# Local attention layers on eight cores: the weighing products from 64x64 tiles to 128x64, with a new order of the step

## The chip, the cores and the metric

The kernel runs on the eight cores of one Trainium2 chip. Each core takes one of eight sequences of 512 tokens with 128 features, and no core needs another's data. The metric is the device time in microseconds (us) of the slowest core. PE is TensorE (the matmul engine), DVE is VectorE, ACT is ScalarE, POOL is GpSimd; SP issues most of the DMAs.

## What is computed

A gated delta net over the sequence (12 heads), and behind it a stack of six layers, each of local attention and a gated feed-forward part. The change touches the attention of this stack. Cut to it:

```python
for i in range(DEPTH):                                   # 6
    x = attn_layer(shift_tokens(x), Wqkv[i], q_scale[i], k_scale[i], Wo[i]) + x
    x = ffn_layer(shift_tokens(x), ln_g[i], ln_b[i], W1[i], b1[i], W2[i], b2[i]) + x

# attn_layer, 16 heads of 64, windows of 32 tokens
q, k = l2norm(q) * qs, l2norm(k) * ksc                   # l2norm: t / max(|t|, 1e-12)
q, k = rotary(q), rotary(k)
sim = einsum('bhwie,bhwje->bhwij', bq, bk2) * 8          # 32 queries x 64 keys (window before, own window)
attn = softmax(where(mask, -max, sim), -1)
out = einsum('bhwij,bhwje->bhwie', attn, bv2)            # the weighing
return out @ Wo

# ffn_layer
xn = layernorm(x) * g + bln
a, gate = split(xn @ W1 + b1)
return a * gelu(gate) @ W2 + b2
```

## The kernel before, in words

The first part of the program (delta_pe and its neighbours, up to about 340 us) is the delta net, untouched by the change. Then come the layers. A core cuts its 512 tokens into four blocks of 128 (BLK), and six layers of four blocks make 24 steps k (NSTEP). All is float32. Features lie on partitions where x is projected; queries, scores and probabilities have tokens on partitions.

What one step k does, by the names of its functions (each is a few instructions with the waits it needs; `run(k)` skips it outside 0 to 23):

- PE `project_rows(k, 0)` and `(k, 1)`: q rows and k rows of the block, two products of 512 columns each. They wait for `v_fin` of k - 4, the same block a layer earlier. `project_values`: v for even and odd heads.
- ACT `square_rows` and DVE `sum_squares`, `floor_stat`, then ACT `guess_stat` and DVE `refine_stat`: one over the norm. DVE `cosine`, `sine`, POOL `add_rope`, `normalise`: the rotary part, times one over the norm.
- PE `turn_qk(k, 0)` (q) and `(k, 1)` (k): eight transposes each; ACT `copy_q`, `copy_k` take them to SBUF. ACT `copy_v` takes v to SBUF, and SP's `spread_v` (lines 1017 to 1031) copies it with eight or ten DMAs of SBUF to SBUF into V2, where for each of four windows w and each head pair hp the 64 keys of the even head lie on partitions 0 to 63 and those of the odd head on 64 to 127.
- PE `scores`: for each of eight head pairs, four windows and two heads a product with 64 rows (the head's features), 32 weight columns (queries) and 64 moving columns (keys). DVE `add_mask`, `maximum`, POOL `subtract`, ACT `exp_scores`, DVE `sum_exp`, `inverse_sum`, POOL `normalise_p`: the softmax.
- PE `turn_p`: eight transposes of the probabilities, ACT `copy_p` takes them to PT, where the keys of the even head lie on partitions 0 to 63 and those of the odd one on 64 to 127.
- PE `weigh`: 64 products with 64 rows (keys), 64 weight columns (the head's value features, from V2) and 32 moving columns (queries, from PT). Four neighbours use the four 64x64 quarters of the array: the row half goes by the head's parity `par`, the column half by the pair's parity z. ACT `copy_out` takes the result to OH, PE `project_out` sums over eight groups of 128 features, DVE `add_attention` adds x.
- The feed-forward part: PE `centre_x`, ACT `square_x`, DVE `sum_x`, ACT `guess_x`, DVE `refine_x`, ACT `norm_x`, PE `turn_x`, ACT `scale_x`, PE `gates` and `up`, ACT `gelus` (with a table load ahead of it and one behind), DVE `gate`, PE `down`, DVE `finish`, which signals `v_fin`.

The steps are pipelined: each engine runs a loop over n, and its body is a list written out by hand, in which every function has its own lag (`scores(e, n - 1)`: while n is projected, n - 1 is scored). Each engine works strictly through its list, and semaphores tie the lists together. Before, PE's list is: turn k (n-1), down (n-4), project_out (n-3), rows 1 (n), centre_x (n-3), values (n-1), rows 0 (n), turn q (n-1), turn_x (n-3), turn_p (n-2), gates (n-3), up (n-3), scores (n-1), weigh (n-2). So scores and weigh stand side by side at the end of the body.

PSUM has eight banks, used in pairs: pair 0 to 2 are shared by rows, transposes, values, scores, turned probabilities and weighed values (the constants ROWS, TURNED, ...; line 933), the two banks of pair 3 by the products of the feed-forward part. The list in brackets behind a function names whose reading must be over before its bank is written again.

`mm` at line 169 issues every product, `turn` at line 179 every transpose. Lines of the page for the rest: 1192 square_rows, 1199 copy_q, 1207 copy_k, 1215 copy_v, 1220 exp_scores, 1227 copy_p, 1234 copy_out, 1298 cosine, 1309 sine, 1316 sum_squares, 1323 floor_stat, 1335 add_mask, 1384 gate; 1280 and 1287 the table loads around gelus (1285), 1434 add_rope, 1441 normalise.

## Time and profile before

| | us |
|---|---|
| time, median of 3 runs | 859.67 |
| lowest and highest of them | 842.88, 903.36 |
| the profiled execution | 845.49 |
| its span on the slowest core (core 6) | 843.7 |
| spans of the eight cores | 826.7 to 843.7 |
| PE busy | 743.1 (88% of the span) |
| DVE, ACT, POOL busy | 536.0, 481.1, 469.6 |

The profile records one execution. The busy shares are means over two stages that are made differently, so what a change in the layers is worth has to be read from windows that hold the layers alone. In the trace a float32 product shows as two records of PE, each with its own weight load (PEld), and a transpose as one; "x128" behind a group counts records. "idle before" is the time for which the engine stood still ahead of the instructions of a group, with what ended it; "issue" there means that the profile shows nothing that was waited for.

### The profile page before, as it was taken

What the parts mean: (1) busy time and instruction counts of PE and PEld (TensorE: products, weight loads), DVE (VectorE), ACT (ScalarE), POOL (GpSimd) and SP (SyncE); (2) the same over time, 40 slices, a digit from 0 to 9 for tenths busy, and PEclk for the clock granted to TensorE, in tenths of its full rate; (3) what the DMA queues carried; (4) which work ended last, traced back from release to release, by engine and by line L of the source; (5) the groups of instructions that cost most, each with busy time, mean ns of one, the idle gap of its engine ahead of it and who ended that gap; (6) DMA issues with size and microseconds to landing.
All of it is one profiled execution on the core that took longest, in us unless ns stands there. A gap on an engine that the chain in (4) does not pass through costs nothing.

```text
span 843.7 us, 29796 instructions; the slowest of 8 cores (826.7 to 843.7 us)
## 1 busy us (share of the span) xinstructions
PE 743.1 (88%) x12566; PEld 590.5 (70%) x12566; DVE 536.0 (64%) x1087; ACT 481.1 (57%) x890; POOL 469.6 (56%) x449
## 2 busy tenths in 40 slices
PE   4789999999999998579898898989998998999866
PEld 3468888888888886245676676766677776777655
DVE  2474466666655423457786878687767788777742
ACT  2654455555554322335675776667666677676645
POOL 1374367655556312168765767686667668675620
PEclk9865799999999999779998999999989999999987
DMA  8500000000000000032433243232424243311220
GB/s 201 159 2 2 2 3 3 3 3 3 3 3 2 2 3 1 0 99 76 104 79 114 77 105 108 72 101 53 124 52 102 65 137 81 98 47 51 52 58 9
DMA packets 42814, 47.61 MB, mean 56 GB/s; under 512 B 16954, under 2 KB 28344, under 8 KB 41912
## 3 DMA queue, kind: packets, MB, share of 16 engines
q1 hardware_dynamic: 41480, 44.12, 19.7%
q8 instruction: 100, 1.64, 0.8%
q10 hardware_dynamic: 1200, 1.57, 0.6%
q14 instruction: 34, 0.28, 0.1%
HBM read 21.03 MB, written 0.26 MB: 25 GB/s over the span
## 4 chain that ended last, share of the span: by engine, by line
PE 77%; DVE 8%; issue 7%; ACT 4%; POOL 3%; DMA 1%; DVEq 0%; SPq 0%; ACTq 0%; POOLq 0%
PE banks L169 64%; PE banks L179 13%; DVE arena L1298 2%; DVE arena L1309 1%; ACT arena L1192 1%; DVE arena L1316 1%; DMA arena<-in_xT 1%; DVE arena L744 1%; DVE arena L261 1%; POOL arena L1441 1%; DVE arena L263 1%; DVE arena L1348 1%; POOL arena L1434 1%; POOL arena L849 0%; POOL arena L1452 0%
## 5 line engine op out<-in xcount | busy, mean ns | idle before, releaser
L169 PE MATMUL banks<-arena 64*64 64x32 f32 (+6 forms) x11718 | 631.7, 252 | 63.3 <-issue 35.5
L169 PEld LDWEIGHTS banks<-arena 64*64 64x64 f32 (+3 forms) x11718 | 489.3, 140 | 187.7 <-issue 144.7
L179 PE MATMUL banks<-arena 128*128 128x128 f32 x848 | 136.1, 301 | 35.0 <-POOL arena L1441 10.1
L179 PEld LDWEIGHTS banks<-arena 128*128 128x128 f32 x848 | 104.7, 152 | 62.9 <-DVE arena L1309 18.5
L1434 POOL TENSOR_TENSOR arena<-arena 128x1024 f32<-128x1024 f32 x48 | 113.5, 2365 | 47.2 <-DVE arena L1309 47.2
L1441 POOL TENSOR_TENSOR arena<-arena 128x1024 f32<-128x1024 f32 x48 | 91.3, 1902 | 44.2 <-DVE arena L265 44.1
L849 POOL TENSOR_TENSOR arena<-arena 128x128 f32<-128x128 f32 x96 | 51.1, 534 | 88.0 <-DVE arena L744 82.1
L744 DVE SCALAR_TENSOR_TENSOR arena<-banks,arena 128x128 f32<-128x128 f32 x192 | 66.5, 350 | 43.5 <-ACT arena L651 34.4
L1447 POOL TENSOR_TENSOR arena<-arena 128x1024 f32<-128x1024 f32 x24 | 45.6, 1902 | 69.4 <-DVE arena L1353 69.4
L1298 DVE TENSOR_TENSOR arena<-banks,arena 128x1024 f32<-128x1024 f32 x48 | 58.5, 1219 | 21.9 <-ACT arena L1192 21.6
L1309 DVE TENSOR_TENSOR arena<-banks,arena 128x512 f32<-128x512 f32 x96 | 61.7, 685 | 0.0
L644 ACT ACTIVATE arena<-banks,arena 128x128 f32<-128x128 f32 x96 | 35.2, 366 | 38.8 <-PE banks L169 37.2
L1316 DVE TENSOR_REDUCE arena<-arena 128x16 f32<-128x1024 f32 x48 | 56.2, 1210 | 0.1
L1192 ACT ACTIVATE arena<-banks 128x1024 f32<-128x1024 f32 x48 | 49.1, 1022 | 11.1 <-PE banks L169 11.1
L1452 POOL TENSOR_TENSOR arena<-arena 128x1024 f32<-128x1024 f32 x24 | 45.6, 1902 | 9.9 <-DVE arena L1342 9.8
L1234 ACT ACTIVATE arena<-banks 128x1024 f32<-128x1024 f32 x24 | 24.6, 1027 | 33.0 <-PE banks L169 33.0
L1241 ACT ACTIVATE arena<-banks 128x128 f32<-128x128 f32 x24 | 6.7, 278 | 60.6 <-PE banks L169 60.6
L691 ACT ACTIVATE arena<-banks 128x256 f32<-128x256 f32 x48 | 19.2, 399 | 30.5 <-PE banks L169 28.9
L1207 ACT ACTIVATE arena<-banks 128x1024 f32<-128x1024 f32 x24 | 24.8, 1034 | 20.5 <-PE banks L179 20.2
L806 DVE TENSOR_TENSOR arena<-arena,banks 64x512 f32<-64x512 f32 x24 | 16.5, 686 | 30.9 <-PE banks L169 15.8
L797 DVE TENSOR_TENSOR arena<-banks,arena 128x128 f32<-128x128 f32 x60 | 17.3, 289 | 28.5 <-PE banks L169 27.7
L651 ACT ACTIVATE arena<-banks,arena 128x128 f32<-128x128 f32 x96 | 34.8, 362 | 0.0
(107 smaller groups left out, 737.3 us busy)
## 6 DMA issues: line engine op xcount, KB each, us to landing
arena<-arena SPq DMA_DIRECT2D x144, 128.0 KB
arena<-in_Wqkv SPq DMA_DIRECT2D x6, 1536.0 KB, 6.9
arena<-arena SPq DMA_DIRECT2D x84, 64.0 KB
arena<-in_Wo SPq DMA_DIRECT2D x6, 512.0 KB
arena<-in_W SPq DMA_DIRECT2D x6, 341.0 KB
arena<-in_Wv ACTq DMA_DIRECT2D x1, 768.0 KB, 10.2
arena<-in_Wg SPq DMA_DIRECT2D x1, 768.0 KB, 6.5
arena<-in_Wo SPq DMA_DIRECT2D x1, 768.0 KB, 7.3
```

Source lines behind the costliest of these rows:

```text
L169: return e.matmul(o, lhsT, rhs, start=start, stop=stop, skip_group_check=True)
L179: return e.transpose(o, i, mat["ident"][0:n, 0:n])
L744: e.scalar_tensor_tensor(out=f, in0=shifted(k, tap), scalar=taps_of(i, k)[:, tap:tap + 1], in1=f, op0=ALU.mult, op1=ALU.add).then_inc(sg(" ...
L849: e.tensor_tensor(f, f, of(PART_buf, UNITS * i + k), ALU.add).then_inc(sg("g_unit"), 1)
L1192: e.activation(flat(SQ[i]), both(ROWS[i]).rearrange("p a n -> p (a n)"), ACT.Square).then_inc(sg(f"a_sq{i}"), 1)
L1298: e.tensor_tensor(of(T1_buf[i], k), by_head(ROWS[i]), bc_at(layer_of(k)["rope"][:, 2 * i, k % NBLK, :], 1, HEADS), ALU.mult).then_inc(sg(f ...
L1309: m = e.tensor_tensor(T2[i][:, :, lo], by_head(ROWS[i])[:, :, hi], bc_at(layer_of(k)["rope"][:, 2 * i + 1, k % NBLK, lo], 1, HEADS), ALU.mult)
L1316: e.tensor_reduce(of(stat_buf, k)[:, i, :], SQ[i], AX, ALU.add).then_inc(sg(f"v_sum{i}"), 1)
L1434: e.tensor_tensor(T1, T1, T2[i], ALU.add).then_inc(sg(f"g_rope{i}"), 1)
L1441: e.tensor_tensor(T1, T1, bc(of(inv_buf, k)[:, i * HEADS:(i + 1) * HEADS], DH), ALU.mult).then_inc(sg(f"g_norm{i}"), 1)
L1447: e.tensor_tensor(PR, PR, bc(of(sm_buf, k), 2 * WIN), ALU.mult).then_inc(sg("g_pn"), 1)
L1452: e.tensor_tensor(of(PR_buf, k), of(PR_buf, k), bc(of(mx_buf, k), 2 * WIN), ALU.subtract).then_inc(sg("g_sub"), 1)
```

## The change

- `weigh` issues 32 products in place of 64. Each takes all 128 rows of V2 for a window and a head pair as weights (64 columns), and 64 moving columns: PT is now twice as wide and holds the even head's probabilities on partitions 0 to 63 of its first half and the odd head's on 64 to 127 of its second, with zeros in the rest, so that one product gives both heads side by side. Neighbouring products go by turns to the column halves of the array (`hp % 2`). The result lies in two runs of 32 columns, 128 apart, in one bank.
- `copy_p` fills PT with two instructions of 64 partitions in place of one of 128; `start_pool` clears PT once.
- The norm's floor is taken by a maximum over pairs: `sum_squares` writes into every second place of a buffer whose other places hold the floor, and `floor_stat` reduces it, in place of a scalar_tensor_tensor.
- The four lists have a new order and new lags, and the functions other PSUM banks: between `scores` and `weigh` now stand `gates_pe` and `up`, and project_out, centre_x, turn_x, gates and up go from lag 3 to lag 4, weigh and turn_p from 2 to 3, scores, the transposes and values from 1 to 2.
- The host lays out Wo for the new order of the heads in OH.

```diff
--- before.py
+++ after.py
@@ -1,3 +1,4 @@
+import itertools
 from contextlib import ExitStack
 
 import numpy as np
@@ -921,8 +922,9 @@
         T1_buf = [late.ring(2, HEADS, DH) for _ in range(2)]
         T2, SQ = late.ring(2, HEADS, DH), late.ring(2, HEADS, DH)
         PR_buf = late.ring(2, HEADS, 2 * WIN)
-        PT = late.take(8, BLK)
+        PT = late.take(8, 2, BLK)
         OH = late.take(8, BLK)
+        sum_buf = late.ring(2, 2, HEADS, 2)
         stat_buf, inv_buf, guess = late.ring(2, 2, HEADS), late.ring(2, 2 * HEADS), late.take(2 * HEADS)
         x_var, x_root = late.take(1), late.take(1)
         mx_buf, sm_buf = late.ring(2, HEADS), late.ring(2, HEADS)
@@ -930,9 +932,9 @@
         G = late.take(3, BLK)
         total = late.take(SEQ)
 
-        ROWS, TURNED, VALUES, SCORES, P_TURNED, WEIGHED = (0, 2), (1, 0), 1, 1, 2, 2
-
-        OUT, X_TURNED, UP, CENTRED, GATES, DOWN = 0, 1, 0, 0, 1, 1
+        ROWS, TURNED, VALUES, SCORES, P_TURNED, WEIGHED = (0, 2), (1, 1), 1, 1, 2, 0
+
+        OUT, X_TURNED, UP, CENTRED, GATES, DOWN = 1, 1, 1, 0, 0, 0
 
         def bank(k, i):
             return psum[:, 2 * k + i, :]
@@ -1127,12 +1129,10 @@
                 freed(e, NSTEP, banks)
                 after(e, "a_pt", k)
                 copied(e, k)
-                for c in range(4):
-                    for w in range(WPB):
-                        for z in range(2):
-                            for par in range(2):
-                                hp, at = 2 * c + z, c * BLK + w * WIN
-                                m = mm(e, bank(WEIGHED, par)[halves(z), at:at + WIN], V2[halves(par), w, hp, :], PT[halves(par), hp, w * WIN:(w + 1) * WIN])
+                for pair_at in range(0, 8, 2):
+                    for w, hp in itertools.product(range(WPB), (pair_at, pair_at + 1)):
+                        o = bank(WEIGHED, hp // 4)[halves(hp % 2)].rearrange("p (c u n) -> p c u n", c=2, u=2)[:, hp // 2 % 2]
+                        m = mm(e, o[:, :, w * WIN:(w + 1) * WIN], V2[:, w, hp, :], PT[:, hp, :, w * WIN:(w + 1) * WIN])
                 m.then_inc(sg("p_av"), 1)
 
         def project_out(e, k, *banks):
@@ -1224,7 +1224,9 @@
                 freed(e, NSTEP, banks)
                 after(e, "p_pt", k)
                 after(e, "p_av", k - 1)
-                e.activation(PT.rearrange("p h n -> p (h n)"), both(P_TURNED).rearrange("p a n -> p (a n)"), ACT.Copy).then_inc(sg("a_pt"), 1)
+                for par in range(2):
+                    m = e.activation(PT[halves(par), :, par, :], both(P_TURNED)[halves(par)].rearrange("p a (h n) -> p (a h) n", n=BLK), ACT.Copy)
+                m.then_inc(sg("a_pt"), 1)
 
         def copy_out(e, k, *banks):
             if run(k):
@@ -1312,15 +1314,18 @@
         def sum_squares(e, k, i, *banks):
             if run(k):
                 after(e, f"a_sq{i}", k)
-                after(e, "v_stat", k - 2, 4, 4)
-                e.tensor_reduce(of(stat_buf, k)[:, i, :], SQ[i], AX, ALU.add).then_inc(sg(f"v_sum{i}"), 1)
+                if k == 0:
+                    e.wait_ge(sg("zeroed"), 1)
+                after(e, "v_stat", k - 2, 4, 1)
+                e.tensor_reduce(of(sum_buf, k)[:, i, :, 0], SQ[i], AX, ALU.add).then_inc(sg(f"v_sum{i}"), 1)
 
         def floor_stat(e, k, *banks):
             if run(k):
                 stat = by_rows(of(stat_buf, k))
                 after(e, "v_sum0", k)
                 after(e, "v_sum1", k)
-                e.scalar_tensor_tensor(out=stat, in0=stat, scalar=NORM_FLOOR ** 2, in1=stat, op0=ALU.max, op1=ALU.max).then_inc(sg("v_stat"), 1)
+                after(e, "v_stat", k - 2, 4, 4)
+                e.tensor_reduce(stat, of(sum_buf, k).rearrange("p a h z -> p (a h) z"), AX, ALU.max).then_inc(sg("v_stat"), 1)
 
         def refine_stat(e, k, *banks):
             if run(k):
@@ -1454,7 +1459,10 @@
         def start_pool(e):
             delta_done(e)
             e.memset(KT[:, :, 0:WIN], 0.0)
-            e.memset(V2_buf[0][:, 0], 0.0).then_inc(sg("zeroed"), 1)
+            for sums in sum_buf:
+                e.memset(sums[:, :, :, 1], NORM_FLOOR ** 2)
+            e.memset(V2_buf[0][:, 0], 0.0)
+            e.memset(PT, 0.0).then_inc(sg("zeroed"), 1)
 
 
 
@@ -1590,66 +1598,66 @@
 
         def layers_pe(e):
             for n in range(NSTEP + 4):
-                turn_qk(e, n - 1, 1, [("v_sin0", n - 1)])
+                project_out(e, n - 4)
+                turn_qk(e, n - 2, 1, [("a_v", n - 3)])
+                centre_x(e, n - 4)
+                project_rows(e, n - 1, 0)
+                turn_qk(e, n - 2, 0, [("a_turned1", n - 2)])
+                turn_p(e, n - 3, [("v_cos1", n - 1), (None, n - 4)])
+                turn_x(e, n - 4)
+                scores(e, n - 2)
+                gates_pe(e, n - 4)
+                up(e, n - 4)
+                weigh(e, n - 3, [("v_sin0", n - 1), (None, n - 4)])
                 down(e, n - 4)
-                project_out(e, n - 3)
-                project_rows(e, n, 1)
-                centre_x(e, n - 3)
-                project_values(e, n - 1, [("v_mask", n - 2)])
-                project_rows(e, n, 0, [("a_turned1", n - 1)])
-                turn_qk(e, n - 1, 0, [("a_v", n - 1)])
-                turn_x(e, n - 3)
-                turn_p(e, n - 2, [("v_sin1", n), (None, n - 3)])
-                gates_pe(e, n - 3)
-                up(e, n - 3)
-                scores(e, n - 1)
-                weigh(e, n - 2)
+                project_values(e, n - 2, [("v_mask", n - 2)])
+                project_rows(e, n, 1, [(None, n - 3), ("v_cos1", n - 1)])
 
         def layers_act(e):
             for n in range(NSTEP + 4):
+                square_rows(e, n - 1, 0)
+                norm_x(e, n - 4)
+                copy_q(e, n - 2)
                 scale_x(e, n - 4)
-                copy_q(e, n - 2)
                 copy_p(e, n - 3)
+                gelus(e, n - 4)
                 guess_stat(e, n - 1)
-                gelus(e, n - 4)
                 copy_out(e, n - 3)
+                exp_scores(e, n - 2)
+                copy_v(e, n - 2)
+                square_rows(e, n, 1)
+                square_x(e, n - 3)
                 copy_k(e, n - 1)
-                exp_scores(e, n - 2)
-                square_x(e, n - 3)
-                square_rows(e, n, 1)
                 guess_x(e, n - 3)
-                copy_v(e, n - 1)
-                norm_x(e, n - 3)
-                square_rows(e, n, 0)
 
         def layers_dve(e):
             for n in range(NSTEP + 4):
-                cosine(e, n - 1, 0, [("a_sq0", n - 1)])
+                add_mask(e, n - 2)
+                maximum(e, n - 2)
+                gate(e, n - 4)
+                sum_squares(e, n - 1, 0)
+                floor_stat(e, n - 1)
+                finish(e, n - 4)
                 refine_stat(e, n - 1)
-                sine(e, n - 1, 0)
-                add_mask(e, n - 2)
-                gate(e, n - 4)
-                maximum(e, n - 2)
-                finish(e, n - 4)
+                sum_exp(e, n - 2)
+                inverse_sum(e, n - 2)
                 add_attention(e, n - 3)
-                sum_exp(e, n - 2)
+                sine(e, n, 1, [("a_sq1", n)])
                 sum_x(e, n - 3)
-                inverse_sum(e, n - 2)
-                cosine(e, n, 1, [("a_sq1", n)])
+                cosine(e, n, 1)
                 refine_x(e, n - 3)
-                sine(e, n, 1)
                 sum_squares(e, n, 1)
-                sum_squares(e, n, 0)
-                floor_stat(e, n)
+                cosine(e, n, 0, [("a_sq0", n)])
+                sine(e, n, 0)
 
         def layers_pool(e):
             for n in range(NSTEP + 2):
-                normalise(e, n - 1, 1)
+                next_tables(e, n - 2)
                 add_rope(e, n - 1, 0)
                 subtract(e, n - 2)
+                normalise(e, n - 1, 1)
                 normalise(e, n - 1, 0)
                 normalise_p(e, n - 2)
-                next_tables(e, n - 1)
                 add_rope(e, n, 1)
 
         block = ctx.enter_context(nc.Block())
@@ -1706,7 +1714,7 @@
     for n in ("Wqkv", "q_scale", "k_scale", "ln_g", "ln_b", "W1", "b1", "W2", "b2"):
         a[n] = np.asarray(inputs["L0_ffn_" + n])
 
-    a["Wo2"] = np.asarray(inputs["L0_ffn_Wo"]).reshape(DEPTH, HEADS // 4, 2, 2, DH, DIM).transpose(0, 3, 1, 2, 4, 5).reshape(DEPTH, INNER, DIM)
+    a["Wo2"] = np.asarray(inputs["L0_ffn_Wo"]).reshape(DEPTH, HEADS // 4, 2, 2, DH, DIM).transpose(0, 1, 3, 2, 4, 5).reshape(DEPTH, INNER, DIM)
     return names, {k: np.ascontiguousarray(v) for k, v in a.items()}
```

## Rows read from the trace of the kernel before

**Rows 1.** Span and mean granted clock of the slowest core.

```profile
core 6: 843.7 us, clock 0.920
```

**Rows 2.** Windows of core 6: busy time by engine, then clock, DMA share, GB/s.

```profile
526.83:537.26 10.43, 10.43 (x51) 7.47 (x45) 4.91 (x12) 5.68 (x9) 5.70 (x4) 0.84 0.16 60
546.47:555.26 8.79, 8.79 (x49) 5.83 (x45) 5.30 (x11) 5.71 (x8) 6.61 (x5) 1.00 0.01 2
421.02:782.95 361.93, 326.32 (x6253) 255.78 (x6252) 279.28 (x516) 251.08 (x380) 244.86 (x138) 0.95 0.32 86
```

**Rows 3.** Chain of waits of core 6 around one step: start us, us, what.

```profile
508.50 1.02 PE banks L179 x8
509.52 7.86 PE banks L169 x36
517.38 0.98 PE banks L179 x9
...
518.36 1.09 PE banks L179 x8
```

**Rows 4.** Timeline of TensorE's matmuls, core 6: start us, length us.

```profile
519.29 3.79 PE L169 MATMUL banks<-arena 128*128 128x128 f32 x171
...
526.83 1.87 PE L179 MATMUL banks<-arena 128*128 128x128 f32 x8
528.50 8.92 PE L169 MATMUL banks<-arena 128*128 128x128 f32 x36
...
539.34 4.59 PE L169 MATMUL banks<-arena 128*128 128x128 f32 x223
545.65 0.89 PE L169 MATMUL banks<-arena 64*64 64x32 f32 x45 [1.72 <-issue]
```

**Rows 5.** The same timeline, the one burst without a gap.

```profile
748.34 5.12 PE L169 MATMUL banks<-arena 128*128 128x128 f32 x268
```

**Rows 6.** Groups by form in that burst, core 6: busy us, mean ns.

```profile
L169 PE MATMUL banks<-arena 64*64 64x32 f32 x128 | 2.2, 220 | 0.0
L169 PE MATMUL banks<-arena 64*32 64x64 f32 x128 | 1.6, 225 | 0.0
```

**Rows 7.** Groups by form in a stretch of the delta stage, core 6.

```profile
L169 PE MATMUL banks<-arena 64*64 64x32 f32 x32 | 1.1, 220 | 0.0
```

**Rows 8.** The page: instructions by engine, and the queue that brings them.

```profile
PE 743.1 (88%) x12566; PEld 590.5 (70%) x12566; DVE 536.0 (64%) x1087; ACT 481.1 (57%) x890; POOL 469.6 (56%) x449
...
q8 instruction: 100, 1.64, 0.8%
```

**Rows 9.** Groups by line over 19 steady steps, core 6.

```profile
L169 PE MATMUL banks<-arena 64*64 64x32 f32 (+4 forms) x5777 | 267.7, 248 | 28.3 <-issue 28.2
...
L1309 DVE TENSOR_TENSOR arena<-banks,arena 128x512 f32<-128x512 f32 x77 | 49.6, 686 | 0.0
L1298 DVE TENSOR_TENSOR arena<-banks,arena 128x1024 f32<-128x1024 f32 x38 | 46.4, 1220 | 9.0 <-ACT arena L1192 8.8 <-issue 0.3
...
L1280 ACT ACT_TABLE_LOAD x19 | 24.4, 1283 | 0.3
...
L1207 ACT ACTIVATE arena<-banks 128x1024 f32<-128x1024 f32 x19 | 19.6, 1034 | 9.8 <-PE banks L179 9.7
...
L1285 ACT ACTIVATE arena<-banks,arena 128x128 f32<-128x128 f32 (+1 forms) x57 | 16.6, 362 | 0.2
L1384 DVE SCALAR_TENSOR_TENSOR arena<-banks,arena 128x128 f32<-128x128 f32 (+1 forms) x57 | 16.2, 342 | 0.0
```

**Rows 10.** One line of the delta stage on 64 partitions, from the page.

```profile
L806 DVE TENSOR_TENSOR arena<-arena,banks 64x512 f32<-64x512 f32 x24 | 16.5, 686 | 30.9 <-PE banks L169 15.8
```

**Rows 11.** Timeline of the DMA queue's issues after one copy of the values.

```profile
536.79 1.75 SPq L1028 DMA_DIRECT2D arena<-arena  x3
...
542.43 0.60 SPq L1031 DMA_DIRECT2D arena<-arena  x1
```

**Rows 12.** Windows of core 6 behind those issues.

```profile
544.00:545.00 1.00, 0.00 (x0) 0.00 (x0) 1.00 (x2) 1.00 (x1) 1.00 (x2) 1.00 0.06 8
```

## The prediction

> **What bounds the kernel now.** I read the cores first: core 6 is the slowest, 843.7 us at a mean granted clock of 0.920 [rows 1]. The profiled execution took 845.5 us, so 1.8 us lie around its span. The median of the three runs shown is 859.7 us, 1.7% above it, and their lowest is 842.9; the sum below is made against 845.5.
>
> Then the windows of the layer stage. Between two equal points of the order, 421.02 and 782.95, lie 19 steps, so a step lasts 361.93 / 19 = 19.05 us. Per step DVE is busy 279.28 / 19 = 14.7, ACT 251.08 / 19 = 13.2, POOL 244.86 / 19 = 12.9, and PE 326.32 / 19 = 17.2 [rows 2]. PE is the bound. What is it made of? I take one step from the chain of waits [rows 3]: 8 transposes of k in 1.02, then 36 records of down, project_out, rows, centre and values in 7.86, then 17 transposes in 0.98 + 1.09 us. (A float32 matmul is two records in the trace, a transpose one.) Gates, up, scores and weigh follow as one burst of 12 + 128 + 128 = 268 records. One burst ran without a gap, in 5.12 us [rows 5], 4.9 without the 0.22 that the last record takes to drain. Sum: 1.02 + 7.86 + 2.07 + 4.9 = 15.85 us of work at full clock. The other 3.2 us of a step are three things:
>
> 1. A gap inside the burst. PE's idle time put down to "issue" sums to 28.2 us in 19 steps, 1.5 per step [rows 9]. All 268 records are there (223 + 45), so it isn't lost records. Its place moves: behind record 171 in one step, behind record 223 in the next [rows 4]. A step has 36 + 17 + 268 = 321 records, so from gap to gap are 321 + 52 = 373 records. The instruction queue brought 100 packets for 2 x 12566 PE instructions, 251 or about 125 records in each [rows 8]; 373 is three times that. I read the gap as PE waiting for its next packet of instructions, because 15 ns records use one up in under 2 us.
> 2. Clock. The mean granted clock of the stretch is 0.95 [rows 2], so 0.05 x 361.93 = 18 us of full-speed work are lost, 0.95 per step. It falls behind bursts: the 44 records from 526.83 took 10.43 us at clock 0.84, and the same ones from 546.47 took 8.79 at 1.00 [rows 2, 4]. About ten of the 19 steps look like the first.
> 3. About 0.75 us of smaller waits.
>
> **The change part by part.** *Weighing.* Before: 64 products on 64x64 tiles, 128 records, 2.2 - 0.22 = 2.0 us, 15.5 ns each [rows 6]. After: 32 products with 128 rows, 64 weight columns and 64 moving columns, 64 records, and neighbours go to the two column halves by turns. No row has this form. From below: two tiles by turns with 64 weight columns ran at (1.1 - 0.22) / 32 = 28 ns a record [rows 7]; 64 x 28 = 1.8 us. From above: the 36 records of the long part are 12 of 512 moving columns and 24 of 128, and 7.86 us over 12 x 512 + 24 x 128 = 9216 columns is 0.85 ns a column [rows 3]: 0.44 us for 512, 0.11 for 128, and 55 ns for 64 if products run one after another, 3.5 us for 64 records. I take 1.8, the nearest form (64 weight columns, tiles by turns): scores run at (1.6 - 0.22) / 128 = 11 ns [rows 6] with 64 moving columns each, 55 ns of stream, which is five in flight, more than two row halves can hold, so column tiles do overlap. PE work becomes 15.85 - 2.0 + 1.8 = 15.65.
>
> The rule that speaks against it is in the Trainium skill, "TensorE: Matmul & The Clock Gate", Part 3: weights load beside a running matmul only where the row group differs. The rows don't bear it out: consecutive 128-row records of 0.11 us each carry a weight load of 128 columns, and would take about twice that without overlap [rows 3].
>
> *Fewer instructions.* 64 records and their 64 weight loads go, half a packet of 251. Gates and up (1.35 us) now stand between scores and weigh. From the scores on a packet lasts 1.4 us (only scores) to 3.5, against about 3.6 that consumption plus gap took before (124 x 15 ns + 1.72) [rows 4]. With 257 records a step, two packet edges and a bit, about half the steps have an edge where 0.5 to 1 us is left to wait, a few more: I take 0.35 per step, as an estimate, ends 0 and 1.5.
>
> *Clock.* What preceded the falls was a burst of tiny products with 2 us of idle in it. It is now two bursts of 1.4 and 1.8 us around dense work. I take 0.2 per step, ends 0 and 0.95.
>
> *ScalarE.* copy_p becomes two instructions of 64 partitions and 1024 elements. Half the partitions save nothing (64x512 took 686 ns, as 128x512 did [rows 9, 10]), so 2 x 1.03 instead of 1.03; ACT is at 14.25 per step. The maximum in place of the floor is a reduce of 64 elements for one of 32, 0.3 for 0.4 us at most: nothing. The memset of PT (2048 columns) and the sums run before the layers, while x is normed; at worst 2 us once. The tables of the next layer (next_tables) move to the head of POOL's order and one step later; POOL is busy 12.9 of 17.3, and the place is behind add_rope1, where it otherwise waits 2 us for sine0: nothing.
>
> *Order.* Now the order itself has to fit; I follow it with the measured durations, time 0 at project_out, 0.1 per semaphore. PE: out to 1.80, turn k 2.82, centre 3.05, rows0 4.77, turn q 5.80, turn p 6.87, turn x 7.0. DVE waits for out: add_attention 1.9 to 2.55, sine1 3.85, sum_x 4.15, cosine1 5.4, refine_x 6.1. ACT: square_x 3.5, copy_k 4.5, guess 5.1, square0 6.1, norm_x 6.5, copy_q 7.55. So scores wait for copy_q and run 7.6 to 9.1 (0.6 lost), gates 9.75, up 10.4 (0.65 each, six records). ACT: scale_x 8.0, copy_p 10.05, table load 1.28 [rows 9] to 11.35, gelu 12.25; DVE has done sum1, cosine0, sine0 (9.85), mask, maximum (12.3) and gates until 13.15. Weigh runs 10.4 to 12.2 and down waits for the gate until 13.2 (1.0 lost), then down 13.9, values 15.6, rows1 17.3. finish is over at 15.3, so rows1 doesn't wait. As long as weigh sets the end, the step is 10.4 + W + 0.7 + 1.75 + 1.75 = 14.6 + W; below W = 2.8 the gate sets it. The softmax chain (exp 17.3, sum 18.6, POOL 20.8) meets turn p at 17.3 + 5.8 = 23.1, and k's norm meets its transposes with 1 us to spare. The step is 17.3 us, with 1.6 of PE waits that the order before didn't have.
>
> *Copies of V.* weigh comes some 9.4 us behind copy_v now (copy ends at 1.05 of the next step, weigh starts at 10.4), against more than a step before. The eight to ten DMAs were issued from 536.79 to 543.03 and the engines were idle from 544 [rows 11, 12]: 7.3 us. It fits with 2 us to spare. The weight loads queue behind them on SP, 14 issues at most and once in four steps, and are through before the next copies.
>
> **Sum.** 17.3 + 0.35 + 0.2 = 17.85 against 19.05: 1.2 less, over 19 steps 23 us. The about 116 us of layer stage outside (filling and draining) stay: 26.9 steps lie between first rows and last down in both orders, the shorter weighing gives what copy_p takes. 845.5 - 23 = 822 us, if all stands 2.8% less.
>
> **Rivals.**
> *A, the column halves run one after another.* Step 14.6 + 3.5 = 18.1, with gap and clock 18.65: -0.4 x 19 = -7.6, 838 us. For it: no row has the form, and the output is in two runs of 32. Against it: the 11 ns of the scores.
> "PSUM — Partial Sum Buffer" of the Trainium skill (Specifications) says that a non-contiguous access slows matmuls significantly, which would bring A or B; no row of the kernel before has a broken output.
> *B, nothing overlaps (slower than before).* Each of 64 records pays load and product, 2 x 55 ns, 7.0 us: step 14.6 + 7.0 + 0.55 = 22.15, +3.1 x 19 = +59, 904 us. Slower by 2% is a step of 19.95, and so from (19.95 - 0.55 - 14.6) / 64 = 75 ns a record on. Against it: the 128-row products above.
> *C, the gap isn't fetch and stays, the clock too.* 17.3 + 1.5 + 0.95, less about 0.8 that falls into the waits at scores and down: 18.95, -2 us, 843. For it: I infer the packet from the spacing alone. The Trainium skill says in "Runtime: NRT & Kernel Launch", Instruction fetch mechanics, that crossing a 16 KiB block is mostly hidden, and by that rule C is how it goes.
> *D, V's copies come late.* Beyond 10.4 us each us costs one; at 3 late, +1.8 x 19 = +34, 880. Against it: 7.3 us measured.
> *E, the waits at scores and down don't arise* (ACT ahead of my chain): 16.6, -46, 799 us.
>
> **How the numbers follow.** Forecast 0.48 (822, own range 806 to 834), A 0.18, C 0.14, B 0.05, D 0.06, E 0.09. Faster by over 2% (about what a measurement of this kernel can tell from no change; below 828.6): most of the forecast, E, a little of A: 0.57. Slower: B, D and a tail of C in which the new waits add up: 0.14. Within 2%: 0.29. The range leaves out B, D and the end of E: 798 to 850.
>
> **What would show it.** Right: weighing of 64 records at 26 to 30 ns; PE idle by "issue" under 0.7 us per step; clock of the layer stage 0.98 or more; scores waiting for copy_q and down for the gate, 0.5 to 1 us each; a step of 17.5 to 18.2. Wrong: 50 ns or more per weighing record, weigh waiting for a DMA, or steady gaps of 1.5 us.

## The result: 2.9% slower, and the profile after

The changed kernel takes 874.84 us (median of 4 runs), the kernel before 854.77 beside it: ratio 1.0285, 95% interval 1.018 to 1.039. Some executions of either kernel run at a lower clock on one die or on both and take longer, and the ratios are made from those in which the two dies agree. The profiled execution's slowest core has a span of 873.4 us; the mean of the eight spans went from 834.0 to 855.5 us. The forecast was 822 us, with a range of 798 to 850.

The cores first. The slowest is another one than before, and its mean granted clock (the share of TensorE's full clock that it was given) is 0.897 where the slowest core before had 0.920 [rows 1]:

```profile
core 0: 873.4 us, clock 0.897
...
core 6: 845.8 us, clock 0.934
```

In the windows I take 17 steps of core 0 between equal points of PE's list. A step lasts 340.89 / 17 = 20.05 us where it was 19.05 on core 6 [rows 2]; as a mean over the eight cores it went from 18.80 to 20.05 (distance of the starts of norm_x between 410 and 790 us, here and in all that follows). The granted clock of the stretch is 0.93:

```profile
453.33:794.22 340.89, 292.63 (x4507) 226.37 (x4506) 282.82 (x460) 236.96 (x357) 219.71 (x127) 0.93 0.31 85
```

PE's timeline of a step without a gap or a clock loss (start, length; brackets: idle time before, and who ended it). Line 180 is `turn` now, 170 is `mm`, 1258 norm_x, 1199 copy_q, 1389 gate:

```profile
734.37 1.04 PE L180 MATMUL banks<-arena 128*128 128x128 f32 x8
735.24 2.19 PE L170 MATMUL banks<-arena 128*128 128x128 f32 x6
737.27 1.91 PE L180 MATMUL banks<-arena 128*128 128x128 f32 x16
741.39 0.33 PE L180 MATMUL banks<-arena 128*128 128x128 f32 x1 [2.21 <-ACT arena L1258]
742.31 5.03 PE L170 MATMUL banks<-arena 64*32 64x64 f32 x204 [0.59 <-ACT arena L1199]
747.76 6.18 PE L170 MATMUL banks<-arena 128*128 128x128 f32 x30 [0.43 <-DVE arena L1389]
753.77 1.04 PE L180 MATMUL banks<-arena 128*128 128x128 f32 x8
754.65 2.18 PE L170 MATMUL banks<-arena 128*128 128x128 f32 x6
756.67 1.91 PE L180 MATMUL banks<-arena 128*128 128x128 f32 x16
760.30 0.33 PE L180 MATMUL banks<-arena 128*128 128x128 f32 x1 [1.72 <-ACT arena L1258]
761.22 12.39 PE L170 MATMUL banks<-arena 64*32 64x64 f32 x234 [0.58 <-ACT arena L1199]
```

Compare the burst of 268 records in 4.59 + 1.72 + 0.89 us [rows 4]. Scores, gates, up and weigh are 204 records in 5.03 us, without a gap. But PE now stands 2.21 us before turn_x and 0.59 us before scores. The list of waits for the 17 steps says the same of all of them:

```profile
PE banks L180 <- ACT arena L1258: 31.3, 17, 2.2
...
PE banks L170 <- ACT arena L1199: 9.9, 17, 0.6
...
PE banks L170 <- issue: 6.1, 6, 2.8
```

That is 1.84 us per step before turn_x, 0.58 before scores and only 0.36 by "issue", where it was 1.5 [rows 9]. PE waits for norm_x, and norm_x waits for the three short operations of refine_x on DVE, called newton in the source (lines 262, 264 and 266). Here is DVE's timeline in another step of the same core:

```profile
557.38 1.21 DVE L1300 TENSOR_TENSOR arena<-banks,arena 128x1024 f32<-128x1024 f32 x1
558.51 0.15 DVE L262 SCALAR_TENSOR_TENSOR arena<-arena 128x1 f32<-128x1 f32 x1
558.69 2.35 DVE L264 SCALAR_TENSOR_TENSOR arena<-arena 128x1 f32<-128x1 f32 x1
561.07 0.16 DVE L266 SCALAR_TENSOR_TENSOR arena<-arena 128x1 f32<-128x1 f32 x1
561.15 1.22 DVE L1320 TENSOR_REDUCE arena<-arena 128x16 f32<-128x1024 f32 x1
...
564.62 1.22 DVE L1340 TENSOR_TENSOR arena<-banks,arena 128x1024 f32<-128x1024 f32 x1
565.86 1.22 DVE L1347 TENSOR_REDUCE arena<-arena 128x16 f32<-128x1024 f32 x1
```

And POOL's timeline of the same stretch:

```profile
558.67 2.35 POOL L1439 TENSOR_TENSOR arena<-arena 128x1024 f32<-128x1024 f32 x1 [1.46 <-DVE arena L1300]
564.84 2.36 POOL L1439 TENSOR_TENSOR arena<-arena 128x1024 f32<-128x1024 f32 x1 [3.82 <-DVE arena L1311]
```

Line 264 is one operation on 128x1 elements, x_var times a constant times x_root. It takes 2.35 us; its neighbours 262 and 266 take 0.15 and 0.16. It began 0.02 us behind POOL's add_rope of k (1439), which takes 2.35 us, and ended with it. Over the whole trace the line's shortest execution is 0.16 us and its longest 2.35; on this shape it took 2.345 us as the mean of the 17 steps from 450 to 780 us, so it is held in every one. Not every DVE operation is: add_mask (1340) and maximum (1347) ran at their usual 1.2 us beside the other add_rope from 564.84 on. They read PSUM and one SBUF tensor, or one SBUF tensor; the newton operations read two tensors from SBUF.

The Trainium skill has this rule in "SBUF — State Buffer", Who interferes with whom: a VectorE instruction with two SBUF inputs contends with a GpSimd instruction that reads SBUF, and whichever comes second blocks for the whole of the other. The trace agrees, with 2.35 us for 0.16.

How the order brings the two together: in the changed list of DVE, cosine of k stands directly ahead of refine_x, and add_rope of k waits for exactly that cosine. So POOL starts when DVE has done the first of the three newton operations, in every step. Before, sine stood behind refine_x, and add_rope could not start until it was done.

### The profile page after: what moved, and what is told of

Read it like the earlier page. It is cut to its first block, busy times and chain, and to the rows that moved or that the text cites. A ratio compares the mean times of both kernels' runs of the same rounds, so it can differ in the third digit from the quotient of the medians.

```text
span 873.4 us, 26735 instructions; the slowest of 8 cores (845.8 to 873.4 us)
## 1 busy us (share of the span) xinstructions
PE 754.4 (86%) x11030; PEld 594.8 (68%) x11030; DVE 578.5 (66%) x1087; ACT 498.7 (57%) x914; POOL 470.8 (54%) x452
## 3 DMA queue, kind: packets, MB, share of 16 engines
q1 hardware_dynamic: 41480, 44.12, 18.6%
## 4 chain that ended last, share of the span: by engine, by line
PE 65%; DVE 19%; issue 6%; ACT 6%; POOL 2%; DMA 1%; DVEq 0%; ACTq 0%; SPq 0%; POOLq 0%
PE banks L170 60%; DVE arena L264 6%; PE banks L180 5%; DVE arena L1300 3%; DVE arena L1311 3%; ACT arena L1199 2%; DMA arena<-in_xT 1%; DVE arena L1365 1%; DVE arena L1376 1%; DVE arena L1340 1%; DVE arena L1347 1%; DVE arena L745 1%; DVE arena L1389 1%; DVE arena L266 1%; POOL arena L1439 1%
## 5 line engine op out<-in xcount | busy, mean ns | idle before, releaser
L170 PE MATMUL banks<-arena 64*32 64x64 f32 (+4 forms) x10182 | 649.9, 269 | 53.6 <-ACT arena L1199 13.9
L170 PEld LDWEIGHTS banks<-arena 64*64 64x64 f32 (+3 forms) x10182 | 497.3, 147 | 187.0 <-issue 119.5
L180 PE MATMUL banks<-arena 128*128 128x128 f32 x848 | 127.1, 290 | 63.0 <-ACT arena L1258 43.1
L180 PEld LDWEIGHTS banks<-arena 128*128 128x128 f32 x848 | 101.6, 147 | 89.0 <-ACT arena L1258 48.8
L1192 ACT ACTIVATE arena<-banks 128x1024 f32<-128x1024 f32 x48 | 49.2, 1025 | 20.1 <-PE banks L170 17.7
L645 ACT ACTIVATE arena<-banks,arena 128x128 f32<-128x128 f32 x96 | 35.1, 366 | 41.8 <-PE banks L170 40.2
L1320 DVE TENSOR_REDUCE arena<-arena 128x16 f32<-128x1024 f32 x48 | 58.1, 1210 | 0.0
L264 DVE SCALAR_TENSOR_TENSOR arena<-arena 128x32 f32<-128x32 f32 (+2 forms) x50 | 54.7, 1094 | 1.7
L1228 ACT ACTIVATE arena<-banks 64x1024 f32<-64x1024 f32 x48 | 49.2, 1025 | 0.3
L1353 DVE TENSOR_REDUCE arena<-arena 128x16 f32<-128x1024 f32 x24 | 29.3, 1219 | 21.1 <-ACT arena L1220 21.1
L798 DVE TENSOR_TENSOR arena<-banks,arena 128x128 f32<-128x128 f32 x60 | 17.3, 288 | 32.7 <-PE banks L170 31.9
L692 ACT ACTIVATE arena<-banks 128x256 f32<-128x256 f32 x48 | 19.1, 399 | 32.7 <-PE banks L170 31.2
L1258 ACT ACTIVATE arena<-banks,arena 128x128 f32<-128x128 f32 x24 | 8.8, 367 | 46.4 <-DVE arena L266 46.4
```

The source lines that it names most:

```text
L170: return e.matmul(o, lhsT, rhs, start=start, stop=stop, skip_group_check=True)
L180: return e.transpose(o, i, mat["ident"][0:n, 0:n])
L264: e.scalar_tensor_tensor(out=var, in0=var, scalar=-0.5, in1=guess, op0=ALU.mult, op1=ALU.mult).then_inc(sg(name), 1)
L1192: e.activation(flat(SQ[i]), both(ROWS[i]).rearrange("p a n -> p (a n)"), ACT.Square).then_inc(sg(f"a_sq{i}"), 1)
L1228: m = e.activation(PT[halves(par), :, par, :], both(P_TURNED)[halves(par)].rearrange("p a (h n) -> p (a h) n", n=BLK), ACT.Copy)
L1320: e.tensor_reduce(of(sum_buf, k)[:, i, :, 0], SQ[i], AX, ALU.add).then_inc(sg(f"v_sum{i}"), 1)
```

## The experiments

Theory P: the loss is this stall, in the chain centre_x, square_x, sum_x, guess_x, refine_x, norm_x, turn_x, scores. Rival O: the new order is late by itself. Rival W: the wide weighing, or the second copy into PT, costs the time. "Step" is the mean over the eight cores of the distance of norm_x's starts, in the one profiled execution of each kernel. Ratios are taken to the kernel before as timed beside each group of runs; its median there went from 854.69 to 865.77 us, so ratios of different groups compare only roughly. "Clock" and "issue" in the last table are means over the eight cores from 450 to 780 us.

**x1, one input.** The three operations of refine_x with one SBUF tensor and a scalar operand:

```diff
-                newton(e, x_var, x_root, "v_newton", k, 3, 1)
+                g = x_root[:, 0:1]
+                e.tensor_scalar(x_var, x_var, LN_EPS, g, ALU.add, ALU.mult).then_inc(sg("v_newton"), 1)
+                after(e, "v_newton", k, 3, 1)
+                e.tensor_scalar(x_var, x_var, -0.5, g, ALU.mult, ALU.mult).then_inc(sg("v_newton"), 1)
+                after(e, "v_newton", k, 3, 2)
+                e.tensor_scalar(x_root, x_var, 1.5, g, ALU.add, ALU.mult).then_inc(sg("v_newton"), 1)
```

> Edit: the changed kernel, but the three operations of refine_x take one SBUF tensor and a [128,1] scalar operand in place of two SBUF tensors (same arithmetic). Theory P (VectorE's operation with two SBUF inputs stands still while GpSimd's add_rope runs): the second operation falls from 2.35 us to under 0.3, turn_x's wait on norm_x from about 1.85 us per step to under 0.5, the step from 20.05 to 18.2 to 18.8 us, ratio to the kernel before 0.96 to 0.99. Rival O (the new order is late anyway, the wait only moves to scores or down): the operation is short, but the step falls by less than 0.5 us, ratio 1.01 or more. If an operation with one SBUF input stands still as well, nothing changes: 1.02 to 1.04.

Measured: ratio to the kernel before 0.956 (0.949 to 0.962), median 826.98 us, step 17.87. First x1's timeline of DVE (1300 is cosine; 1382, 1384 and 1386 are the three operations):

```profile
510.35 1.21 DVE L1300 TENSOR_TENSOR arena<-banks,arena 128x1024 f32<-128x1024 f32 x1
511.48 0.20 DVE L1382 TENSOR_SCALAR arena<-arena 128x1 f32<-128x1 f32 x1
511.72 0.21 DVE L1384 TENSOR_SCALAR arena<-arena 128x1 f32<-128x1 f32 x1
511.96 0.21 DVE L1386 TENSOR_SCALAR arena<-arena 128x1 f32<-128x1 f32 x1
```

Its timeline of POOL, with add_rope:

```profile
511.64 2.37 POOL L1444 TENSOR_TENSOR arena<-arena 128x1024 f32<-128x1024 f32 x1 [1.33 <-DVE arena L1300]
```

And its timeline of PE over one step:

```profile
542.70 1.04 PE L180 MATMUL banks<-arena 128*128 128x128 f32 x8
543.57 2.19 PE L170 MATMUL banks<-arena 128*128 128x128 f32 x6
545.59 2.02 PE L180 MATMUL banks<-arena 128*128 128x128 f32 x17
548.12 5.06 PE L170 MATMUL banks<-arena 64*32 64x64 f32 x204 [0.51 <-ACT arena L1199]
553.58 6.18 PE L170 MATMUL banks<-arena 128*128 128x128 f32 x30 [0.40 <-DVE arena L1394]
559.59 1.04 PE L180 MATMUL banks<-arena 128*128 128x128 f32 x8
```

POOL runs beside operations two and three, and they take 0.21 us. turn_x follows turn_p without a wait (17 transposes in one row), and a step at full clock is 559.59 - 542.70 = 16.9 us. The layer clock is 0.98. Six lines of source are worth 5 to 7% of the changed kernel's time: the medians say 5.5% (874.84 to 826.98), the two ratios 7% (1.029 to 0.956), the slowest span of the profiled executions 6% (873.4 to 819.2). P holds, O falls; the gain is a little above what I had written.

**x2, refine_x ahead of cosine.** The operations as they are, their place changed:

```diff
-                cosine(e, n, 1)
                 refine_x(e, n - 3)
+                cosine(e, n, 1)
```

> Edit: the changed kernel, with refine_x ahead of cosine of k in VectorE's list, so that add_rope (which waits for that cosine) can't have started when the newton operations run. P: all three operations under 0.3 us, VectorE idles about 0.5 to 0.9 us ahead of refine_x instead, the step falls by 1.2 to 1.8 us, ratio 0.96 to 0.99. O: ratio 1.01 or more.

Measured: 0.973 (0.957 to 0.988). From the timeline of DVE, core 2:

```profile
509.64 0.16 DVE L262 SCALAR_TENSOR_TENSOR arena<-arena 128x1 f32<-128x1 f32 x1 [0.71 <-ACT arena L1251]
509.84 0.16 DVE L264 SCALAR_TENSOR_TENSOR arena<-arena 128x1 f32<-128x1 f32 x1
510.03 0.16 DVE L266 SCALAR_TENSOR_TENSOR arena<-arena 128x1 f32<-128x1 f32 x1
```

All three operations took 0.16 us in their old form, and DVE idled 0.71 us ahead of them. The layer clock of x2's cores 2, 3, 6 and 7 is 0.97 to 0.98, about that of x1, and their step is 18.6 us (the other four have 0.87 to 0.90, and the step over all eight is 19.1). So the place removes the stall as the form does, but it costs what DVE idles: cosine comes later, and PE's transposes now wait 0.9 us per step for it on those four cores (17.0 us in 18 waits on core 2).

**x9, add_rope in two halves.** To see how long a two-input operation is held:

```diff
-                e.tensor_tensor(T1, T1, T2[i], ALU.add).then_inc(sg(f"g_rope{i}"), 1)
+                for hs in (slice(0, HEADS // 2), slice(HEADS // 2, HEADS)):
+                    m = e.tensor_tensor(T1[:, hs], T1[:, hs], T2[i][:, hs], ALU.add)
+                m.then_inc(sg(f"g_rope{i}"), 1)
```

> Edit: the changed kernel, but add_rope is two GpSimd instructions of 512 elements in place of one of 1024. Theory P (VectorE's two-input operation waits for the end of the GpSimd instruction that is running): the second newton operation of x falls from 2.35 to 1.1 to 1.3 us, turn_x's wait from about 1.85 to 0.6 to 0.9 us, and half to two thirds of the loss to the one-input version comes back: ratio 0.97 to 1.00. If the stall had to do with add_rope as a whole, or with the semaphore, it stays at 2.35 us: 1.02 to 1.04.

Measured: 1.008 (1.001 to 1.015), step 19.89. The three newton operations in x9's timeline of DVE:

```profile
501.43 0.15 DVE L262 SCALAR_TENSOR_TENSOR arena<-arena 128x1 f32<-128x1 f32 x1
501.61 1.27 DVE L264 SCALAR_TENSOR_TENSOR arena<-arena 128x1 f32<-128x1 f32 x1
502.92 1.19 DVE L266 SCALAR_TENSOR_TENSOR arena<-arena 128x1 f32<-128x1 f32 x1
```

POOL's two halves in the same stretch:

```profile
501.59 2.50 POOL L1440 TENSOR_TENSOR arena<-arena 128x512 f32<-128x512 f32 x2 [1.20 <-DVE arena L1300]
```

The second operation is held for 1.27 us, one POOL instruction of 512, as P says. Then POOL's second half has started before the third operation comes, and holds that for another 1.19. So the time lost is nearly the same: turn_x still waits 1.68 us per step (26.9 us in 16), where I had expected 0.6 to 0.9. My expectation of the wait and the ratio was wrong, because I had forgotten the third operation. The miss makes the mechanism plainer: what blocks is a single instruction, and a chain of short operations is caught by each that starts between its links.

**x3, the weighing alone; x4, the order alone.** x3 is the kernel before with the wide weighing; the order, lags, banks and floor stay. x4 is the changed kernel with the old weighing. The core of x3's edit (x4 takes the same lines back):

```diff
-                for c in range(4):
-                    for w in range(WPB):
-                        for z in range(2):
-                            for par in range(2):
...
+                for pair_at in range(0, 8, 2):
+                    for w, hp in itertools.product(range(WPB), (pair_at, pair_at + 1)):
...
-                e.activation(PT.rearrange("p h n -> p (h n)"), both(P_TURNED).rearrange("p a n -> p (a n)"), ACT.Copy).then_inc(sg("a_pt"), 1)
+                for par in range(2):
+                    m = e.activation(PT[halves(par), :, par, :], both(P_TURNED)[halves(par)].rearrange("p a (h n) -> p (a h) n", n=BLK), ACT.Copy)
```

> Edit: the kernel before (its order, lags, banks and floor) with the 128x64 weighing, the two copies into PT and its zeros. Here no newton operation of x meets add_rope. P: the weighing is not what costs; 64 records in place of 128 take about 1.9 us instead of 2.0, half a packet of instructions less per step takes 0.3 to 0.9 us of the 1.5 us gap away, the longer copy_p is covered: ratio 0.965 to 1.00. Rival W (the wide weighing or its copies cost the time): ratio 1.01 or more.

> Edit: the changed kernel (its order, lags, banks and floor) with the old weighing of 64 products on 64x64 tiles and one copy_p. P: the second newton operation stays at 2.35 us, turn_x waits 1.7 us or more per step, and the gap by issue grows by 0.3 to 1 us per step over the 0.45 of the changed kernel: ratio to the kernel before 1.02 to 1.06. Rival W: with the old weighing back the loss is gone, ratio 1.00 or less.

Measured: x3 0.949 (0.935 to 0.963), median 822.61, step 17.86. x4 1.025 (1.018 to 1.033), step 20.73. In x4 the second newton operation still takes 2.35 us and turn_x waits 1.86 us per step (27.9 us in 15), as expected. Rival W falls: the weighing gains time in the order before, by the ratio more than the 0 to 3.5% that I had expected. PE's idle time by "issue" is 0.42 us per step in x3, against 1.71 in the kernel before (both as means over the cores): 1.3 us less, above the 0.3 to 0.9 that I had expected.

**x8, the order alone without the stall; x7, the kernel before with the one-input form.** Both edits are x1's six lines.

> Edit: x4 (new order, old weighing) with the one-input refine_x. P: the stall goes here as well, worth the same 6 to 7% as with the new weighing: ratio 0.96 to 0.99, a little above x1 by the longer instruction stream. Rival: with 128 weighing records the gap by issue returns in full and takes the gain, ratio 1.00 or more.

> Edit: the kernel before with the one-input refine_x and nothing else. P: in the order before, refine_x runs mostly clear of add_rope (its three operations lost 0.2 to 0.6 us per step together), so the ratio is 0.985 to 1.00. If the one-input form helped by itself and not by its place, it would be 0.95 or less as in x1.

Measured: x8 0.977 (0.951 to 1.003). The stall is worth 5% here (1.025 against 0.977; I had written 6 to 7%), but the ratio's interval reaches past 1, so whether the new order alone is a gain isn't settled. x7: median 865.74 us beside 865.77, and its six runs gave no ratio with an interval; it shows no gain. Its profile leaves room for a small one: the step is 18.37 us on the two cores with a layer clock of 0.96, and 18.68 to 18.86 on the five cores of the kernel before that have 0.96. That is some 0.4 us per step that the form may cure in the order before, and these runs don't settle whether it does.

x8 also tells something of the gap. Its scores and weigh are apart as in the changed kernel, with gates and up between them, but it has 128 weighing records. Its timeline of PE:

```profile
526.07 3.72 PE L170 MATMUL banks<-arena 64*32 64x64 f32 x179 [0.51 <-ACT arena L1201]
531.50 9.21 PE L170 MATMUL banks<-arena 64*64 64x32 f32 x119 [1.71 <-issue]
```

It stands 1.71 us inside the weighing, and over 450 to 780 us, as a mean of the cores, 1.41 us per step by "issue". So moving the two bursts apart does little for the gap (1.71 us in the kernel before, 1.41 here), and halving the weighing's records does most of it (0.81 in x1, 0.42 in x3).

**x10, no turns.** x3 with the products of one column half all ahead of those of the other:

```diff
-                for pair_at in range(0, 8, 2):
-                    for w, hp in itertools.product(range(WPB), (pair_at, pair_at + 1)):
+                for half in range(2):
+                    for hp, w in itertools.product(range(half, 8, 2), range(WPB)):
```

> Edit: x3 (order before, new weighing) with the products in another sequence: all sixteen of one column half, then all of the other, instead of by turns. Theory from the prediction (neighbours in different column halves overlap, in the same half they run one after another): a record takes 50 to 58 ns instead of 29, the weighing 3.2 to 3.7 us instead of 1.9; most of the 1.5 us stands in PE's path, ratio to the kernel before 0.98 to 1.03. Rival (the turns don't matter, 30 ns is the rate at which records of this form issue): under 35 ns a record, ratio 0.94 to 0.96 as x3.

Measured: 0.974 (0.958 to 0.989), step 17.98. x10's timeline of PE (the second row is the rest of a weighing behind a gap, so it holds this form alone):

```profile
548.07 6.61 PE L170 MATMUL banks<-arena 128*128 128x128 f32 x204
...
641.84 3.42 PE L170 MATMUL banks<-arena 128*64 128x64 f32 x58 [0.34 <-issue]
```

And x3's, the same two kinds of row:

```profile
532.93 4.92 PE L170 MATMUL banks<-arena 128*128 128x128 f32 x204
...
643.64 1.96 PE L170 MATMUL banks<-arena 128*64 128x64 f32 x58 [0.44 <-issue]
```

(3.42 - 0.22) / 58 = 55 ns a record without turns, (1.96 - 0.22) / 58 = 30 ns with them: these are the two bounds of the prediction, 55 and 28. The burst is 1.7 us longer. Yet the step in the profiles is only 0.12 us longer than x3's. The gap fell from 0.42 to 0.15 us. The granted clock rose from 0.96 to 1.00, worth about 0.04 x 17.9 = 0.7. And PE's waits for other engines fell from 0.85 to 0.29 us per step, most of it the wait of its transposes for POOL's normalise, 0.37 in x3 and nothing in x10. My expectation that most of the 1.5 us would stand in PE's path was wrong. How small the cost is in device time is less sure: the medians, 826.76 and 822.61 us, differ by 0.5%, the ratios, 0.974 and 0.949, by 2.5%.

**x5, x11, x12: what remains.** x5 is x3 with the one-input refine_x; x11 is x5 with the pairwise floor; x12 is x11 with refine_x as it was, so the whole change but its order. x13 is x11 once more with more rounds.

```diff
-                e.scalar_tensor_tensor(out=stat, in0=stat, scalar=NORM_FLOOR ** 2, in1=stat, op0=ALU.max, op1=ALU.max).then_inc(sg("v_stat"), 1)
+                after(e, "v_stat", k - 2, 4, 4)
+                e.tensor_reduce(stat, of(sum_buf, k).rearrange("p a h z -> p (a h) z"), AX, ALU.max).then_inc(sg("v_stat"), 1)
```

> Edit: x3 (order before, new weighing) with the one-input refine_x. P: 0.0 to 0.4 us per step less than x3, ratio 0.935 to 0.95, if anything the fastest of all. If the order is what matters it stays behind x1 at 0.956.

> Edit: x5 with the floor by a pairwise maximum (the last part of the change that x3 and x5 leave out): everything of the change but the order, plus the one-input refine_x. The floor has two SBUF inputs in x5 and can wait for GpSimd there too (280 ns median, 843 at most in the kernel before), a reduce has one. Theory P: 0.22 us each, step the same within 0.3 us, ratio 0.94 to 0.96. Rival: the strided output of sum_squares costs: ratio above 0.965.

> Edit: the whole change except its order, lags and banks (weighing, copies into PT, pairwise floor), with refine_x as it was. P: the weighing carries the gain and the order carries the loss: ratio 0.94 to 0.955, within 1% of x13. Rival: if the floor's faster form needs the one-input refine_x beside it to bear fruit, x12 is over 1% slower than x13.

> Edit: none to x11 (the order before, everything else of the change, one-input refine_x); timed in more rounds beside x12. P: 0.935 to 0.955, and the step about 17.1 us as in x11's profile. Rival: x11's profile caught a good execution, and the ratio is that of x5, 0.95 or more, with a step of 17.6.

| | order | weighing | refine_x | floor | ratio to before (95%) | step, us | clock | issue, us per step |
|---|---|---|---|---|---|---|---|---|
| before | old | old | two inputs | old | 1 | 18.80 | 0.956 | 1.71 |
| changed | new | new | two inputs | new | 1.029 (1.018 to 1.039) | 20.05 | 0.929 | 0.35 |
| x1 | new | new | one input | new | 0.956 (0.949 to 0.962) | 17.87 | 0.978 | 0.81 |
| x4 | new | old | two inputs | new | 1.025 (1.018 to 1.033) | 20.73 | 0.915 | 0.72 |
| x8 | new | old | one input | new | 0.977 (0.951 to 1.003) | 18.90 | 0.955 | 1.41 |
| x3 | old | new | two inputs | old | 0.949 (0.935 to 0.963) | 17.86 | 0.962 | 0.42 |
| x5 | old | new | one input | old | 0.951 (0.944 to 0.959) | 17.62 | 0.969 | 0.47 |
| x12 | old | new | two inputs | new | 0.969 (0.960 to 0.977) | 17.70 | 0.968 | 0.46 |
| x11 | old | new | one input | new | 0.948 (0.926 to 0.970) | 17.06 | 0.990 | 0.50 |
| x13 | old | new | one input | new | 0.961 (0.950 to 0.972) | 17.55 | 0.960 | 0.45 |

x11 and x13 are the same kernel, and their profiles differ by 0.5 us per step, all of it with the clock, 0.99 and 0.96. So the short step of x11's profile is not the floor's doing, as the rival had it. Their ratios, 0.948 and 0.961, also show how far one kernel scatters from group to group. x12 is 0.8% behind x13, within their intervals. Three ratios lie above what I had written: x5's a hair (0.935 to 0.95), x13's (0.935 to 0.955), and x12's by over 1% (0.94 to 0.955). Of x1, x3, x5 and x13, none can be called the best by these runs. x3 is the smallest edit.

How much faster than before they are depends on what is compared. The ratios say 4 to 5%. The slowest spans of the profiled executions say 3%: 843.7 us before, and 819.2, 819.1, 818.3 and 817.5 in x1, x3, x5 and x13. In the comparisons beside x1, x3 and x5 the kernel before took longer (860.72 and 865.77) than beside the changed kernel (854.77). So 3 to 5% is what the record supports.

## Why the prediction was wrong

**The step that failed** is *Order*, at "cosine1 5.4, refine_x 6.1. ACT: ... norm_x 6.5, copy_q 7.55. So scores wait for copy_q and run 7.6". I gave the three newton operations 0.7 us, about what they took in most steps of the kernel before (438.10 to 438.88 us in one), and in the same paragraph didn't follow POOL against DVE. In the step whose DVE rows stand above, counted from project_out (1.75 us ahead of the transposes at 555.16), newton ends at 7.8, norm_x at 8.2, copy_q at 9.1 and scores start at 9.2: 1.6 us late. A step at full clock in PE's timeline says the same: from 742.31 to the next burst at 761.22 are 18.9 us, with 1.72 of wait before turn_x, and 17.3 + 1.6 = 18.9. I had no wait at all before turn_x; over the 17 steps it is 1.84 us. The wait before scores is as I had it (0.58 for 0.6), the one before down is shorter (0.43 in the step shown, for 1.0).

**The second term it broke** is the clock. I had taken 0.2 us per step; at 0.929 it is 0.07 x 20.05 = 1.4. In x1, without the stall, it is 0.022 x 17.87 = 0.4. So of the 2.2 us between the changed kernel and x1 some 1.8 are PE's wait itself and about 1.0 the clock behind it, less 0.46 of gap that comes back. That the clock is lower with the stall is what two pairs of kernels show (0.929 against 0.978, and 0.915 against 0.955 in x4 and x8); why it falls they don't.

**What held.** Weighing: 1.8 us expected; 56 records that stand alone in an early step take (1.85 - 0.22) / 56 = 29 ns each, 1.9 us for 64, and x10 shows the upper bound, 55 ns, where the turns are taken away; rivals A and B fall, and so does the doubt that the output in two runs of 32 raises. V's copies were never waited for (no DMA in PE's waits, rival D falls). Those 56 records, from the timeline of the changed kernel:

```profile
401.04 1.85 PE L170 MATMUL banks<-arena 128*64 128x64 f32 x56 [0.69 <-DVE arena L1311]
```

**What agreed by luck.** The step without the stall was 17.85 expected and 17.87 measured in x1, but the three terms of that sum were all off: a step at full clock is 16.9 us and not 17.3, the gap 0.81 and not 0.35, the clock's share 0.4 and not 0.2. The gap of 0.35 in the changed kernel equals my number only because that kernel waits elsewhere. And I counted a step as 321 records, where my own rows give 36 + 25 + 268 = 329 (6253 in 19 steps), and 265 for the changed one (4507 in 17) in place of 257; from gap to gap are then 381 records, still about three packets. Rival E's step of 16.6 is not what its terms give either, which is 17.3 - 1.6 + 0.55 = 16.25.

**The packets.** The page after has

```profile
q8 instruction: 88, 1.44, 0.7%
```

which is 2 x 11030 / 88 = 251 instructions in each, as before [rows 8]; together with x8, and with x10, where the same records spread over a longer time leave only 0.15 us of gap, this speaks for the reading of the gap as waiting for instructions, but no run took the fetch away, so it is argued and not shown. Rival C (gap and clock stay) was wrong in the gap and right in the clock, for another reason than it gave.

**What the trace of before could have told.** The same three operations are lines 261, 263 and 265 there. DVE's timeline in one step of core 6:

```profile
554.37 0.39 DVE L261 SCALAR_TENSOR_TENSOR arena<-arena 128x1 f32<-128x1 f32 x1
554.79 0.65 DVE L263 SCALAR_TENSOR_TENSOR arena<-arena 128x1 f32<-128x1 f32 x1
555.48 0.39 DVE L265 SCALAR_TENSOR_TENSOR arena<-arena 128x1 f32<-128x1 f32 x1
```

And POOL's timeline of the same stretch (1447 is normalise_p, 1415 and 1418 are next_tables):

```profile
552.84 1.90 POOL L1447 TENSOR_TENSOR arena<-arena 128x1024 f32<-128x1024 f32 x1 [2.17 <-DVE arena L1353]
554.70 0.73 POOL L1415 TENSOR_TENSOR arena<-arena 128x256 f32<-128x256 f32 x1
555.38 0.89 POOL L1418 TENSOR_TENSOR arena<-arena 128x128 f32<-128x128 f32 x2
```

The first operation ends with normalise_p, the second with the instruction of next_tables that began just ahead of it. On this shape line 263 took 0.16 us in 19 of the 24 steps and 0.65 to 0.66 in the five in which next_tables ran beside it. An operation of one fixed shape that takes 0.16 us or 0.65 is being held by something. Asking what made the long ones long would have shown POOL beside them, and the new order puts the longest of POOL's instructions beside every one.

**Where the change's parts stand.** The wide weighing gains 3 to 5% in the order before: 0.94 us per step, with 1.3 us less gap and 0.7 us more of waits for other engines (0.13 before, 0.85 in x3). The order brings nothing measurable with either weighing once the stall is gone (x1 against x3, x8 against before), and with the stall it costs 6% (1.029 against x12's 0.969).

## What to carry to other kernels

When an order is moved, follow VectorE and GpSimd against each other too, not only the semaphores: here a tiny VectorE operation with two SBUF inputs lasted until the GpSimd instruction that it met was over (2.35 us for 0.16), and as it stood in a chain that PE waits for, this was paid in every step. Give such operations one tensor and a scalar operand, or a place where GpSimd is idle. And look at the spread of a line's durations in the profile, one shape at a time, not only at its mean.

## What was not expected of the hardware

- A 128x1 operation held for 2.35 us by a GpSimd instruction that it shares no data with; halving that instruction moved half of the hold to the next operation (1.27 and 1.19 us).
- A `tensor_scalar` with a second [128,1] tensor as its scalar operand was not held: 0.20 to 0.21 us beside the same add_rope.
- 1.7 us more of matmul work per step (x10 against x3) cost 0.12 us of step in the profiles: the granted clock went from 0.96 to 1.00, the gap from 0.42 to 0.15 us, and waits for other engines shrank. By the ratios it cost more (0.974 against 0.949).
- Products of 128x64 in alternating column halves take 30 ns a record and 55 ns in the same half, although they share all 128 rows.
